# A fused Mamba-2 and MXFP4 layer on one core: the taps of C in front of the scan, the outputs at the end of the slot, a third buffer for C, and the sigmoid in the memory of the broadcast decays

## The chip, the cores and the metric

The kernel runs on one core of one Trainium2 chip. The metric is the device time of one execution, in microseconds (us). The core has five engines with instruction streams of their own, which run in order and wait for one another on semaphores: TensorE (PE; PEld is its weight load), VectorE (DVE), ScalarE (ACT), GpSimd (POOL) and SyncE (SP), which here issues nearly all DMAs.

## The reference

The input u is 2 sequences of 4096 tokens with 256 features. Two residual layers follow one another, each behind a layer norm:

```
xBCzA = layernorm(u) @ W_in.T                  # 256 x, 2048 B, 2048 C, 256 z, 32 A columns
xBC   = causal convolution of 4 taps over time, per channel, plus a bias
dt    = softplus(A);  decay per step exp(-dt)
# 32 heads of 8 channels, each with a state of 64:
state = state * decay + B x;   y = C . state + D * x     (in chunks, by matrix products)
u1    = u + (y * silu(z + z_bias)) @ W_out.T
out   = u1 + mxfp4_quant(layernorm(u1)) @ mxfp4_quant(weight).T + bias
```

## The kernel before

The 8192 tokens are cut into 16 blocks of 512. A block goes through 18 slots (`FRONT`, line 42), one for each of the 16 pairs of heads, one for x ("X", slot 10) and one for z ("Z", slot 14). The order on each engine is written out by hand; the `body` function of each engine is called once a block and runs over the slots. What a pair needs is spread over three slots, so in slot v three pairs are in work: the *front* pair of slot v, the *back* pair of slot v-1 and the *old* pair of slot v-2. The text calls the front pair of slot v "pair v", B(v) and C(v) its two tiles of 128 channels by 512 tokens.

The front of a pair, for B in bank `psB` and for C in bank `psC`:

- PE projects (`project`, 12 matmuls each), ACT makes the last tap with the bias (`conv_last`, line 1087, into the result buffer) and the third tap into `TAP` (`conv_next`, line 1095), DVE adds the first tap to the result and the second to `TAP` (`conv_first`, lines 504 and 507), POOL adds the two (`add_taps`, line 817). PE may project into a bank again when DVE has read it (semaphore step b1 or c1).

The back of a pair, once B and C are done:

- PE transposes B (`tokens`), ACT copies it (`b_tokens`, line 1100); PE makes the scores C.B (`scores`, line 1452), the states (`states`, line 1430) and the logarithms of the decays (`decays`, line 1441); ACT takes their exponential into `LM` (line 1105); DVE runs the recurrence over chunks (`scan`, line 515), writes the carry and multiplies scores by `LM` into `MM` (`masked`, line 526).

The old pair: PE multiplies C with the states and `MM` with x (`outputs`, lines 1468 and 1473, into `psY`), ACT copies `psY` to one of two `YSB` buffers (line 1111), and SP stores it to DRAM in two DMAs (`store_y`). `YSB` of pair v may be written when the stores of pair v-2 have landed (semaphores `st_y`).

In the kernel before, B and C of a pair lie in one tile `BC[e]`, e being the pair modulo 2. DVE's order in a slot is: taps of B(v), scan and `masked` of pair v-1, taps of C(v). PE's order is: projection of B(v), `tokens` v-1, `outputs` v-2, other work, projection of C(v), `scores`, `states`, `decays` of v-1, other work. ACT copies `outputs` between `b_tokens` and the C projection.

Beside the pairs, each slot holds a piece of the other layers: `u_transpose` (slots 0, 1), the projection of A (2), x transposed and copied (3, 13), weighing of x by POOL (`weighted`, line 833; slots 4, 15), the decays of the chunks (4, 12), `c_project` (9, 11) and `c_linear` (7, 17) with the layer norm and the quantization of the block before between them on DVE, ACT and POOL (`c_exponents` in slots 13 and 16, `c_binade`, `round_up`, `round_down` in slots 14 and 1 to 3), `a_exp` and `a_sigmoid` on ACT (15), and `load_c` on SP in slot 2, which loads a block's stored outputs and its decays, broadcast (`ECS`, half of tile `EU`), for POOL's `c_step` in slots 5 to 9.

## Time and profile before

| | before |
|---|---|
| median of 3 runs | 1936.96 us (1933.9 to 1942.21) |
| profiled execution | 1937.22 us, span 1935.4 us, granted clock 0.972 |
| PE busy | 1687.5 us (87%), 36194 matmuls |
| DVE busy | 1438.1 us (74%) |
| ACT busy | 1334.3 us (69%) |
| POOL busy | 1217.2 us (63%) |
| DMA | 92.98 MB, mean 48 GB/s |
| chain that ended last | PE 36%, DVE 23%, ACT 19%, POOL 8%, issue 8%, DMA 4% |

The first 74 us load and split the weights, the last 56 us finish the last block; between them lie 16 blocks. In the lists of instructions a row gives the start in us, the duration in us, the engine, the line, the operation with output and inputs, the number of instructions, and in brackets the idle time of that engine before it with what ended it. Ends of matmuls are modelled and overlap the next start, so lengths of slots are read from one start to another.

### The profile page before, as it was taken

Reading aid. Unit: us, or ns where it says so; the run is one execution under the profiler, and the core shown is the slowest. Engines: PE = TensorE matmul, PEld = TensorE weight load, DVE = VectorE, ACT = ScalarE, POOL = GpSimd, SP = SyncE. Lnnn points to the kernel's source line nnn. Section 1 sums busy time; section 2 is a strip of 40 time slices with the busy share of each in tenths; the row PEclk is TensorE's granted clock in tenths of the full one; section 3 lists DMA queues with packets and bytes.
Section 4 is the critical chain, followed back from the end, with each engine's and each line's share of the span. In section 5 each row is a group of like instructions: output and inputs, shape, how many; then the busy total and the mean of one; then the engine's idle time right before and its main releaser. Section 6 shows DMA issues by size and latency. Waiting matters only on the chain.

```text
span 1935.4 us, 83266 instructions
## 1 busy us (share of the span) xinstructions
PE 1687.5 (87%) x36194; PEld 1340.3 (69%) x36194; DVE 1438.1 (74%) x2623; ACT 1334.3 (69%) x2398; POOL 1217.2 (63%) x1208
## 2 busy tenths in 40 slices
PE   3888989999898999989899998989999898999872
PEld 2666767777676777767677776767777676777751
DVE  4776778786777878778787877878787787878662
ACT  5765777676767767677776767777676777767540
POOL 2454666757666675866667576666758666665643
PEclk8898999999999999999999999999999999999985
DMA  6000202121020211202021120202012020212101
GB/s 155 22 22 14 81 17 80 27 60 47 22 78 22 80 26 49 58 22 77 22 81 27 46 60 20 79 22 81 26 47 61 21 78 22 70 27 64 28 21 59
DMA packets 174052, 92.98 MB, mean 48 GB/s; under 512 B 78585, under 2 KB 169466, under 8 KB 173690
## 3 DMA queue, kind: packets, MB, share of 16 engines
q1 hardware_dynamic: 172420, 87.28, 16.3%
q8 instruction: 288, 4.72, 1.0%
q14 instruction: 74, 0.61, 0.1%
q10 hardware_dynamic: 1270, 0.38, 0.1%
HBM read 51.43 MB, written 36.18 MB: 45 GB/s over the span
## 4 chain that ended last, share of the span: by engine, by line
PE 36%; DVE 23%; ACT 19%; POOL 8%; issue 8%; DMA 4%; SPq 2%; ACTq 0%; DVEq 0%; POOLq 0%
PE ps L1398 19%; DVE TAP L507 5%; DVE BC L504 5%; ACT TAP L1095 5%; ACT BC L1087 4%; DVE MM L526 4%; PE ps L1381 4%; POOL BC L817 3%; PE ps L1452 3%; DMA yo_d<-YSB 3%; ACT LM L1105 3%; PE ps L1430 2%; PE ps L1518 2%; PE ps L1441 2%; PE ps L1468 2%
## 5 line engine op out<-in xcount | busy, mean ns | idle before, releaser
L817 POOL TENSOR_TENSOR BC<-BC,TAP 128x512 f32<-128x512 f32 x512 | 663.5, 1296 | 532.6 <-DVE TAP L507 528.1
L1398 PE MATMUL ps<-UT,WALL 128*128 128x260 f16 x6912 | 868.0, 275 | 90.9 <-DVE TAP L507 88.5
L1398 PEld LDWEIGHTS ps<-UT,WALL 128*128 128x128 f16 x6912 | 641.2, 98 | 230.3 <-DVE TAP L507 115.2
L1087 ACT ACTIVATE BC<-ps,PAR 128x512 f32<-128x512 f32 x512 | 397.9, 777 | 416.0 <-PE ps L1398 414.5
L504 DVE SCALAR_TENSOR_TENSOR BC<-ps,PAR,BC 128x512 f32<-128x512 f32 x512 | 381.6, 745 | 113.3 <-ACT TAP L1095 110.7
L507 DVE SCALAR_TENSOR_TENSOR TAP<-ps,PAR,TAP 128x512 f32<-128x512 f32 x544 | 403.5, 742 | 0.0
L1095 ACT ACTIVATE TAP<-ps,PAR 128x512 f32<-128x512 f32 x544 | 369.7, 680 | 0.2 <-POOL BC L817 0.2
L515 DVE TENSOR_TENSOR_SCAN SCR<-D,ps 128x144 f32<-128x144 f32 x256 | 115.8, 452 | 188.6 <-PE ps L1430 187.4
L526 DVE TENSOR_TENSOR MM<-ps,LM 128x512 f32<-128x512 f32 x256 | 176.6, 690 | 83.6 <-ACT LM L1105 83.5
L1452 PEld LDWEIGHTS ps<-BC 64*64 64x64 f32 x8192 | 144.7, 135 | 82.1 <-POOL BC L817 58.1
L1452 PE MATMUL ps<-BC 64*64 64x64 f32 x8192 | 179.3, 225 | 24.6 <-ACT YSB L1111 14.3
L1381 PE MATMUL ps<-CF,BC 128*128 128x128 f32 x1024 | 160.6, 280 | 15.4 <-ACT LM L1105 8.5
L1105 ACT ACTIVATE LM<-ps 128x512 f32<-128x512 f32 x256 | 153.3, 599 | 25.3 <-PE ps L1441 24.9
L1100 ACT ACTIVATE BTK<-ps 128x512 f32<-128x512 f32 x256 | 152.3, 595 | 4.4 <-PE ps L1381 2.4
L1381 PEld LDWEIGHTS ps<-CF,BC 128*128 128x128 f32 x1024 | 116.0, 142 | 37.8 <-POOL BC L817 17.3
L1468 PE MATMUL ps<-BC,SCR 128*16 128x64 f32 x4096 | 111.5, 226 | 15.0 <-DVE MM L526 11.5
L1430 PE MATMUL ps<-XW,BTK 128*32 128x32 f32 x8192 | 118.0, 199 | 0.3 <-ACT BTK L1100 0.3
L1468 PEld LDWEIGHTS ps<-BC,SCR 128*16 128x16 f32 x4096 | 70.8, 112 | 62.4 <-issue 62.3
L1441 PE MATMUL ps<-RM,RS 73*64 73x128 bf16 x2048 | 107.1, 226 | 1.0 <-issue 1.0
L1473 PE MATMUL ps<-MM,XD 128*32 128x64 f32 x4096 | 106.5, 220 | 0.0
L1430 PEld LDWEIGHTS ps<-XW,BTK 128*32 128x32 f32 x8192 | 89.4, 112 | 17.7 <-issue 0.4
L1111 ACT ACTIVATE YSB<-ps 128x192 f32<-128x192 f32 x256 | 86.0, 336 | 22.0 <-PE ps L1473 11.2
(152 smaller groups left out, 1932.9 us busy)
## 6 DMA issues: line engine op xcount, KB each, us to landing
yo_d<-YSB SPq DMA_DIRECT2D x256, 64.0 KB
...
yd_d<-YSB SPq DMA_DIRECT2D x256, 32.0 KB
...
YDO<-yo_d SPq DMA_DIRECT2D x128, 64.0 KB
...
```

Of the source, the lines that this page charges most:

```text
L504: v_.scalar_tensor_tensor(halves(dst), tap(src, 0), par[:, 0:1], halves(dst), ALU.mult, ALU.add).then_inc(f_dve.sem, 1)
L507: v_.scalar_tensor_tensor(t, tap(src, 1), par[:, 1:2], t, ALU.mult, ALU.add).then_inc(f_dve.sem, 1)
L526: v_.tensor_tensor(halves(MM[:, :]), psS, halves(LM[:, :]), ALU.mult).then_inc(m_dve.sem, 1)
L817: g_.tensor_tensor(dst, dst, TAP[tile][:, :], ALU.add).then_inc(f_pool.sem, 1)
L1087: a_.activation(halves(dst), tap(src, 3), ACT.Identity, bias=par[:, 4:5], scale=par[:, 3:4]).then_inc(f_act.sem, 1)
L1095: a_.activation(halves(TAP[tile][:, :]), tap(src, 2), ACT.Copy, scale=par[:, 2:3]).then_inc(f_act.sem, 1)
L1105: a_.activation(LM[:, :], psT, ACT.Exp).then_inc(b_act.sem, 1)
L1381: return nc.tensor.transpose(dst, src, (ident if idt is None else idt))
L1398: i = mm(dst, w[:, k, wp, :], utp[:, k, up, cols], start=n == 0, stop=n == KT * len(PARTS) - 1, skip_group_check=quadrant)
L1430: i = mm(psN3[jn * 32:(jn + 1) * 32, :, 1 + 2 * sub:3 + 2 * sub], BTK[:, sub, jn * 32:(jn + 1) * 32], XW[:, sub, base:base + 32].rearrange ...
L1452: i = mm(psS[half * Q:(half + 1) * Q, h, sub * Q:(sub + 1) * Q], BC[e][h * NS:(h + 1) * NS, 0, t:t + Q], BC[e][h * NS:(h + 1) * NS, 1, t:t ...
L1468: mm(psY[sub * 32:sub * 32 + 16, Q + half * Q:2 * Q + half * Q], SCR[:, j, :, 2 * sub + half], BC[e][:, 1, t:t + Q], start=True, stop=True)
```

## The change

1. DVE's taps of C(v) are issued ahead of scan and `masked` of pair v-1.
2. `outputs` of pair v-2 go to the end of the slot: on PE behind `decays`, on ACT the copy to `YSB` behind `LM`; `masked` of pair v-1 then waits until the `YSB` copy of pair v-2 is done, since those matmuls read the old `MM`. `scores` wait for the `YSB` copy of the pair before that and for the last `masked`.
3. B and C get buffers of their own, two for B (`BB`) and three for C (`CC`); ACT's last tap of C(v) waits for `outputs` of pair v-3 instead of v-2.
4. The memory for it comes from `ZS`, which becomes an alias of `ECS`. `load_c` waits for POOL's gate products (`gz`) of the block that follows.
5. On SP, `store_y` goes to the end of the slot, behind the loads of the rows, and `load_c` to the end of slot 1.

```
-                    if v >= 2 and FRONT[v - 2] not in ("X", "Z"):          # SP
-                        store_y(b, FRONT[v - 2], g0 + FRONT[v - 2])
-                    if v < 2 and c:
-                        store_y(b - 1, NP - 2 + v, g0 - 2 + v)
...
-                    if v == 2 and c:
-                        load_c(b - 1)
...
+                    if v >= 2 and FRONT[v - 2] not in ("X", "Z"):
+                        store_y(b, FRONT[v - 2], g0 + FRONT[v - 2])
+                    if v < 2 and c:
+                        store_y(b - 1, NP - 2 + v, g0 - 2 + v)
+                    if v == 1 and c:
+                        load_c(b - 1)
...
+                sync.wait_ge(a_pool.sem, a_pool.after("gz", min(b + 1, NBLK - 1)))      # load_c
...
-            def masked(g):                                                  # DVE
+            def masked(g, out_g):
+
                 dve.wait_ge(b_pe.sem, b_pe.after("s", g))
+                if out_g is not None:
+                    dve.wait_ge(y_act.sem, y_act.after("ysb", out_g))
...
-                    if has_back:
-                        scan(bb, back, gb)
-                        carry((back + 1) % NP, gb + 1)
-                        masked(gb)
                     if front == "X":
...
-                        conv_first(tv, 1, front, BC[front % 2][:, 1, :])
+                        conv_first(tv, 1, front, CC[(b * NP + front) % 3][:, :])
+                    if has_back:
+                        scan(bb, back, gb)
+                        carry((back + 1) % NP, gb + 1)
+                        masked(gb, out_pair(b, v))
...
-                    if has_out:                                             # ACT
-                        ob = b if v >= 2 else b - 1
-                        outputs(old, go, (ob * (NP // 2) + old // 2) * YST_DMAS)
...
-                        act.wait_ge(y_pe.sem, y_pe.after("y", g0 + front - 2))
-                        conv_last(tv, 1, front, BC[front % 2][:, 1, :])
+                        act.wait_ge(y_pe.sem, y_pe.after("y", g0 + front - 3))
+                        conv_last(tv, 1, front, CC[(b * NP + front) % 3][:, :])
                         conv_next(tv, 1, front)
                     if has_back:
                         decays(gb)
+                    if has_out:
+                        ob = b if v >= 2 else b - 1
+                        outputs(old, go, (ob * (NP // 2) + old // 2) * YST_DMAS)
...
-                    if has_out:                                             # PE
-                        outputs(bo, old, go)
                     first(v)
...
                     if has_back:
-                        scores(tb, eb, gb)
+                        scores(tb, eb, gb, out_earlier(b, v))
                         states(bb, back, gb)
                         decays(eb, hb)
+                    if has_out:
+                        outputs(bo, old, go)
                     second(v)
```

The order on DVE, slot 9 and the start of slot 10, before. `ps0` is the bank of B and `ps1` that of C; SCR is written by the scan, MM by `masked`:

```order
L504 SCALAR_TENSOR_TENSOR BC1<-ps0,PAR,BC1 128x512
L507 SCALAR_TENSOR_TENSOR TAP0<-ps0,PAR,TAP0 128x512
L515 SCALAR_TENSOR_TENSOR SCR<-D0,ps2 128x144
L520 TENSOR_SCALAR ps2<-SCR,CF 128x16
L526 TENSOR_TENSOR MM<-ps2,LM 128x512
L504 SCALAR_TENSOR_TENSOR BC1<-ps1,PAR,BC1 128x512
L507 SCALAR_TENSOR_TENSOR TAP1<-ps1,PAR,TAP1 128x512
L504 SCALAR_TENSOR_TENSOR XC1<-ps0,PAR,XC1 128x512
L507 SCALAR_TENSOR_TENSOR TAP0<-ps0,PAR,TAP0 128x512
L562 TENSOR_TENSOR XRB<-ps3,EU 128x512
```

and now:

```order
L514 SCALAR_TENSOR_TENSOR BB1<-ps0,PAR,BB1 128x512
L517 SCALAR_TENSOR_TENSOR TAP0<-ps0,PAR,TAP0 128x512
L514 SCALAR_TENSOR_TENSOR CC2<-ps1,PAR,CC2 128x512
L517 SCALAR_TENSOR_TENSOR TAP1<-ps1,PAR,TAP1 128x512
L525 SCALAR_TENSOR_TENSOR SCR<-D0,ps2 128x144
L530 TENSOR_SCALAR ps2<-SCR,CF 128x16
L539 TENSOR_TENSOR MM<-ps2,LM 128x512
L514 SCALAR_TENSOR_TENSOR XC1<-ps0,PAR,XC1 128x512
L517 SCALAR_TENSOR_TENSOR TAP0<-ps0,PAR,TAP0 128x512
L575 TENSOR_TENSOR XRB<-ps3,EU 128x512
```

The two instructions on `ps1` have moved ahead of SCR, ps2 and MM, in a plain slot as in slot 10.

The order on PE, slot 10 (the projections of x, `ps0` and `ps1` from UT1) and the start of slot 11, before. `ps3<-CF` is the transpose of B, the two rows of `outputs` read SCR and MM:

```order
L1398 MATMUL ps0<-UT1,WALL 128x260 x12
L1381 MATMUL ps3<-CF,BC1 128x128 x4
L1468 MATMUL ps2<-BC0,SCR 16x64 x8
L1473 MATMUL ps2<-MM,XD 32x64 x8
L1398 MATMUL ps1<-UT1,WALL 128x260 x12
L1452 MATMUL ps2<-BC1 64x64 x16
L1430 MATMUL ps2<-XW,BTK 32x16x2 x16
L1441 MATMUL ps3<-RM1,RS1 64x2x64 x8
L1398 MATMUL ps0<-UT0,WALL 128x260 x12
L1468 MATMUL ps2<-BC1,SCR 16x64 x8
```

and now:

```order
L1411 MATMUL ps0<-UT1,WALL 128x260 x12
L1394 MATMUL ps3<-CF,BB1 128x128 x4
L1411 MATMUL ps1<-UT1,WALL 128x260 x12
L1466 MATMUL ps2<-CC1,BB1 64x64 x16
L1443 MATMUL ps2<-XW,BTK 32x16x2 x16
L1454 MATMUL ps3<-RM1,RS1 64x2x64 x8
L1481 MATMUL ps2<-CC0,SCR 16x64 x8
L1486 MATMUL ps2<-MM,XD 32x64 x8
L1411 MATMUL ps0<-UT0,WALL 128x260 x12
L1531 MATMUL ps3<-WOT,YDO 128x256 x4
```

The rows with SCR and MM have moved from behind the transpose to behind RM and RS (`decays`).

The order on SP in slots 1 to 3, before. EU from ecs_d begins `load_c`, EU from the input ends it; RS and RM are the rows for `decays`:

```order
L329 DMA yd_d<-YSB0 8x16x64
L331 DMA yo_d<-YSB0 128x128
L320 DMA RS1<-cs_d 6x512
L322 DMA RM1<-cs_d 3x16x64
L347 DMA EU<-ecs_d 128x1x512 x2
L353 DMA YDO<-yo_d 128x1x128 x4
L355 DMA YDO<-yd_d 128x2x256
L353 DMA YDO<-yo_d 128x1x128 x4
L355 DMA YDO<-yd_d 128x2x256
L357 DMA EU<-in_L0_attn_u 128x4x256
L271 DMA LNU<-in_L0_attn_u 128x4x256
L329 DMA yd_d<-YSB1 8x16x64
L331 DMA yo_d<-YSB1 128x128
```

and now:

```order
L338 DMA yd_d<-YSB1 8x16x64
L340 DMA yo_d<-YSB1 128x128
L357 DMA EU<-ecs_d 128x1x512 x2
L363 DMA YDO<-yo_d 128x1x128 x4
L365 DMA YDO<-yd_d 128x2x256
L363 DMA YDO<-yo_d 128x1x128 x4
L365 DMA YDO<-yd_d 128x2x256
L367 DMA EU<-in_L0_attn_u 128x4x256
L329 DMA RS1<-cs_d 6x512
L331 DMA RM1<-cs_d 3x16x64
L280 DMA LNU<-in_L0_attn_u 128x4x256
L338 DMA yd_d<-YSB0 8x16x64
L340 DMA yo_d<-YSB0 128x128
```

The store of YSB0 that stood two rows of loads ahead of EU now stands behind EU, YDO, one pair of row loads and LNU; the row loads that stood ahead of EU stand behind it too.

## Rows read from the trace of the kernel before

**Rows 1.** Busy time by engine in one block's length: length, PE, PEld, DVE, ACT, POOL, clock
```profile
529.00:642.00 113.00, 102.57 (x2255) 81.76 (x2254) 87.12 (x160) 81.14 (x146) 75.24 (x76) 1.00 0.17 48
```

**Rows 2.** PE in order of time, first projection of a slot: slots 4, 7, 8, 9, 10
```profile
996.07 1.50 PE L1398 MATMUL ps<-UT,WALL 128*128 128x260 f16 x12
...
1015.35 1.49 PE L1398 MATMUL ps<-UT,WALL 128*128 128x260 f16 x12
...
1022.44 1.49 PE L1398 MATMUL ps<-UT,WALL 128*128 128x260 f16 x12
...
1027.68 1.50 PE L1398 MATMUL ps<-UT,WALL 128*128 128x260 f16 x12
...
1034.75 1.50 PE L1398 MATMUL ps<-UT,WALL 128*128 128x260 f16 x12
```

**Rows 3.** The same for slots 11, 13, 14, 17 and the next block's slot 4
```profile
1041.16 1.50 PE L1398 MATMUL ps<-UT,WALL 128*128 128x260 f16 x12
...
1052.96 1.50 PE L1398 MATMUL ps<-UT,WALL 128*128 128x260 f16 x12
...
1058.75 1.48 PE L1398 MATMUL ps<-UT,WALL 128*128 128x256 f16 x12
...
1076.19 1.50 PE L1398 MATMUL ps<-UT,WALL 128*128 128x260 f16 x12
...
1109.02 1.55 PE L1398 MATMUL ps<-UT,WALL 128*128 128x260 f16 x12
```

**Rows 4.** ACT and DVE in order of time, first work on slot 9's projection of B
```profile
1029.29 0.78 ACT L1087 ACTIVATE BC<-ps,PAR 128x512 f32<-128x512 f32 x1 [0.90 <-PE ps L1398]
...
1030.70 0.72 DVE L504 SCALAR_TENSOR_TENSOR BC<-ps,PAR,BC 128x512 f32<-128x512 f32 x1
```

**Rows 5.** DVE in order of time, first taps of C in slots 5 and 6
```profile
1009.94 0.74 DVE L504 SCALAR_TENSOR_TENSOR BC<-ps,PAR,BC 128x512 f32<-128x512 f32 x1
...
1015.61 0.74 DVE L504 SCALAR_TENSOR_TENSOR BC<-ps,PAR,BC 128x512 f32<-128x512 f32 x1
```

**Rows 6.** Groups of instructions by line: count | busy us, mean ns | idle before
```profile
L817 POOL TENSOR_TENSOR BC<-BC,TAP 128x512 f32<-128x512 f32 x512 | 663.5, 1296 | 532.6 <-DVE TAP L507 528.1
...
L507 DVE SCALAR_TENSOR_TENSOR TAP<-ps,PAR,TAP 128x512 f32<-128x512 f32 x544 | 403.5, 742 | 0.0
...
L526 DVE TENSOR_TENSOR MM<-ps,LM 128x512 f32<-128x512 f32 x256 | 176.6, 690 | 83.6 <-ACT LM L1105 83.5
...
L1111 ACT ACTIVATE YSB<-ps 128x192 f32<-128x192 f32 x256 | 86.0, 336 | 22.0 <-PE ps L1473 11.2 <-DMA yo_d<-YSB 10.7
...
L833 POOL TENSOR_TENSOR XW<-XD,WDT 64x512 f32<-64x512 f32 x64 | 68.6, 1071 | 4.9
```

**Rows 7.** PE in order of time: its waits in slots 6, 10, 11 and 12
```profile
1015.12 0.40 PE L1381 MATMUL ps<-IDB,XQ 128*128 128x128 bf16 x4 [0.86 <-ACT WDT L1163]
...
1039.80 0.41 PE L1452 MATMUL ps<-BC 64*64 64x64 f32 x13 [0.67 <-ACT YSB L1111]
...
1043.31 0.43 PE L1468 MATMUL ps<-BC,SCR 128*16 128x64 f32 x16 [0.64 <-DVE MM L526]
...
1050.17 1.50 PE L1398 MATMUL ps<-UT,WALL 128*128 128x260 f16 x12 [0.66 <-DVE TAP L507]
```

**Rows 8.** DVE in order of time: exponents of slot 13, first taps of slot 15
```profile
1062.57 0.67 DVE L581 TENSOR_REDUCE QE<-QX 128x16 f32<-128x512 f32 x1
...
1069.26 0.75 DVE L504 SCALAR_TENSOR_TENSOR BC<-ps,PAR,BC 128x512 f32<-128x512 f32 x1
```

**Rows 9.** SP's queue in order of time: `load_c` and what follows it
```profile
1104.28 1.22 SPq L347 DMA_DIRECT2D EU<-ecs_d  x2
...
1114.05 0.50 SPq L271 DMA_DIRECT2D LNU<-in_L_attn_u  x1
```

**Rows 10.** The chain that ended last: start, us, what
```profile
1115.25 4.78 DMA yo_d<-YSB
...
1882.92 1.69 DMA yo_d<-YSB
```

More of the change, by code:

```diff
@@ L112, in build @@
         VEA, RSTDA, NBA = sb("VEA", [P, NSUB]), sb("RSTDA", [P, NSUB]), sb("NBA", [P, NSUB])
-        BC = [sb(f"BC{e}", [P, 2, T]) for e in range(2)]
+        BB = [sb(f"BB{e}", [P, T]) for e in range(2)]
+        CC = [sb(f"CC{e}", [P, T]) for e in range(3)]
         TAP = [sb(f"TAP{i}", [P, T]) for i in range(2)]
@@ L149, in build @@
         ECS = EU[:, 0:2 * T].rearrange("p (c t) -> p c t", c=2)
+        ZS = ECS
         UC = EU[:, 2 * T:4 * T].rearrange("p (s d) -> p s d", s=NSUB)
@@ L241, in conv_turn, with out_pair, out_earlier @@
             return b * (NP + 1) + (v if v < 14 or last and v < 10 else v - 1) - (1 if last and v > 10 else 0)
+        def out_pair(b, v):
+            if v < 2:
+                return b * NP - 2 + v if b else None
+            return b * NP + FRONT[v - 2] if FRONT[v - 2] not in ("X", "Z") else None
+        def out_earlier(b, v):
+            for w in range(v - 1, v - 4, -1):
+                g = out_pair(b, w) if w >= 0 else out_pair(b - 1, SLOTS + w) if b else None
+                if g is not None:
+                    return g
+            return -1
         def first_block(b):
@@ L247, in pair_turn, with run_blocks @@
             return conv_turn(b, FRONT.index(j), last)
-        def run_blocks(engine, body):
+        def run_blocks(body):
             body(0, 0, c=False, tail=False)
             body(1, 1, tail=False)
-            if UNROLLED:
-                for b in range(2, NBLK - 2):
-                    body(b, b % 2)
-            else:
-                with engine.Fori(0, (NBLK - 4) // 2) as k:
-                    for p in range(2):
-                        body(k * 2 + 2 + p, p)
+            for b in range(2, NBLK - 2):
+                body(b, b % 2)
             body(NBLK - 2, 0, ln=False)
@@ L408, in _ @@
             load_rows(0, 0, 0)
-            run_blocks(sync, body)
+            run_blocks(body)
             store_y(NBLK - 1, NP - 2, NG - 2)
@@ L777, in _ @@
             carry(0, 0)
-            run_blocks(dve, body)
+            run_blocks(body)
             scan(NBLK - 1, NP - 1, NG - 1)
-            masked(NG - 1)
+            masked(NG - 1, NG - 2)
             c_binade(NBLK - 2, 1)
@@ L949, in body @@
                     elif front != "Z":
[L950 removed]
+                        add_taps(tv, 0, BB[front % 2][:, :])
                     if v == 4:
@@ L1026, in _ @@
             a_gate(0, 0, 1)
-            run_blocks(pool, body)
+            run_blocks(body)
             q_clip(NBLK - 2, 1)
@@ L1360, in _ @@
             act.wait_ge(w_par.sem, w_par.after("par", 4))
-            run_blocks(act, body)
+            run_blocks(body)
             b_tokens(NG - 1)
+            decays(NG - 1)
             outputs(NP - 2, NG - 2, (NG // 2 - 1) * YST_DMAS)
-            decays(NG - 1)
             outputs(NP - 1, NG - 1, (NG // 2 - 1) * YST_DMAS)
@@ L1443, in decays, with scores @@
                 i.then_inc(b_pe.sem, 1)
-            def scores(tv, e, g):
+            def scores(tv, e, g, out_g):
+                pe.wait_ge(y_act.sem, y_act.after("ysb", out_g))
+                pe.wait_ge(m_dve.sem, m_dve.after("m", g - 1))
                 pe.wait_ge(f_pool.sem, f_pool.after("c", tv))
-                pe.wait_ge(y_act.sem, y_act.after("ysb", g - 1))
                 for sub in range(NSUB):
@@ L1452, in scores @@
                             i = mm(psS[half * Q:(half + 1) * Q, h, sub * Q:(sub + 1) * Q],
-                                   BC[e][h * NS:(h + 1) * NS, 0, t:t + Q],
-                                   BC[e][h * NS:(h + 1) * NS, 1, t:t + Q], start=True, stop=True)
+                                   BB[e][h * NS:(h + 1) * NS, t:t + Q],
+                                   CC[g % 3][h * NS:(h + 1) * NS, t:t + Q], start=True, stop=True)
                 i.then_inc(b_pe.sem, 1)
             def outputs(b, j, g):
-                e = j % 2
                 if j == 0:
@@ L1468, in outputs @@
                         mm(psY[sub * 32:sub * 32 + 16, Q + half * Q:2 * Q + half * Q], SCR[:, j, :, 2 * sub + half],
-                           BC[e][:, 1, t:t + Q], start=True, stop=True)
+                           CC[g % 3][:, t:t + Q], start=True, stop=True)
                 for hh in range(2):
@@ L1715, in _ @@
             pe.wait_ge(ld_rc, N_RC * 16)
-            run_blocks(pe, body)
+            run_blocks(body)
             last = NBLK - 1
             tokens(pair_turn(last, NP - 1, True), 1, NG - 1)
-            outputs(last, NP - 2, NG - 2)
-            scores(pair_turn(last, NP - 1, True), 1, NG - 1)
+            scores(pair_turn(last, NP - 1, True), 1, NG - 1, NG - 3)
             states(last, NP - 1, NG - 1)
             decays(1, NG // 2 - 1)
+            outputs(last, NP - 2, NG - 2)
             pe.wait_ge(c_dve.sem, c_dve.after("out0", last - 1))
```

13 lines of the change are left out of this document (5 added, 8 removed).

## The prediction

> **What bounds the kernel now.** I read the page's busy shares first: PE leads with 87%, the other four lie between 63% and 74%, so no engine is full. The busy time of one block's length says the same in a form that can be multiplied: of 113.00 us PE works 102.57, DVE 87.12, ACT 81.14, POOL 75.24, all at full clock [rows 1]. So at most 113.00 - 102.57 = 10.4 us a block can be won before PE itself is the bound.
>
> Next I looked for where PE stands still, by the starts of the first projection of each slot. Slot 8 takes 1027.68 - 1022.44 = 5.24 us and has no wait in it; that is PE's own length of a plain slot. Slot 10 holds the same kinds of work and takes 1041.16 - 1034.75 = 6.41. Slots 4 to 6 take 19.28, 11 and 12 together 11.80, 13 takes 5.79, 14 to 16 take 17.44, and from slot 17 to the next slot 4 it is 32.83; the block's period is 1109.02 - 996.07 = 112.95 [rows 2, 3]. Slots 7 to 9 are full of matmuls.
>
> Third I looked at what ends PE's waits. They are small and end on different engines: ACT's copies, DVE's `masked`, DVE's taps of C [rows 7]. Behind the taps of C stands a loop over slots: taps of C(v-1) on DVE, POOL's add (1.30 us, rows 6), scores, states and decays on PE, ACT's exponential, `masked` (0.69, rows 6), and only then DVE may take the taps of C(v). From tap to tap that loop took 1015.61 - 1009.94 = 5.67 us [rows 5], 0.43 more than PE needs. The change cuts it open, since the taps of C(v) no longer stand behind `masked` of pair v-1.
>
> **The change part by part.** No instruction is added or removed; all that counts is order and waits. I followed one new block, slot after slot, with PE's lengths as above, a lag of 1030.70 - 1027.68 = 3.02 us from the start of a projection to DVE's first tap on it [rows 2, 4], and the means of the lines.
>
> *Slot 10: 1.17 us goes.* PE waited there for the bank of C and then 0.67 us for a `YSB` copy [rows 7] that stood on ACT behind a wait for POOL. Now the scores want the copy of the slot before, and the taps of C(9) are taken ahead of the scan. Next late is POOL's add of C(9), behind a norm's root and a gate product; by my sum it ends 0.3 us before the scores want it. So 6.41 becomes 5.24.
>
> *Slots 11 and 12: 0.9 goes.* The wait of 0.64 us for `masked` [rows 7] ends: the outputs of pair 9 now stand behind `c_project`. Of the 0.66 us in slot 12 for the taps of C(10) about 0.25 goes: on DVE statistics and a residual, and on ACT the normalization, still stand ahead of these taps. The bounds are 0.4 and 1.3, the last being both waits whole.
>
> *Slots 4 to 6: 0.45 goes of what waits there.* In slot 4 POOL weighs x (two instructions of 1.07 us, rows 6) between its adds of B(4) and C(4). DVE will be done with C(4) some 2 us sooner, but the add of C(4) cannot follow sooner than the B add and 2.14 us of weighing, and B is not made earlier. So the wait for DVE becomes a wait for POOL; 0.2 goes. In slot 6 PE waits 0.86 us for ACT's `WDT` [rows 7]. The outputs now lie between the decays and this wait, but the `YSB` copy (0.34, rows 6) stands ahead of `WDT` on ACT as well; 0.25 goes. Bounds: 0 and 1.8.
>
> *Slots 13 to 17 and 0: 0.25 goes.* From the start of the exponents to the first taps of slot 15 DVE takes 1069.26 - 1062.57 = 6.69 us [rows 8]: exponents, scan, `masked`, POOL's scaling and clipping, rounding. PE's projection in slot 16 waits for those taps. The change doesn't shorten this. It only swaps what stands ahead: before, `masked` of pair 11 and then C(12); now C(12), which waits in this slot behind ACT's normalization and its copies of x, and then scan and `masked`. I find the exponents starting within 0.3 us of where they did. The same chain comes again in slots 16 and 17, and the transposes in slot 0 wait for its end. Bounds: -1.0 and 2.5.
>
> *Slots 1 to 3, 7 to 9: nothing,* PE is full there.
>
> *The moved stores: 0.25 is lost.* `load_c` now starts once the stores of pair 15 have landed and, with the load of LNU, held SP for 1114.55 - 1104.28 = 10.27 us [rows 9]. The rows of pair 3 and the store of pair 0 stand behind it. A store issued behind these loads landed 4.78 us after its issue, against 1.69 on an empty queue [rows 10]. Added up from the copy of pair 15: about 0.7 of issue, 1.69, 10.27, about 1 for the rows, 0.7 and 4.78, together 19.1 us until `YSB` is free for pair 2. That copy is wanted three slots later; at the pace of slots 4 to 6 that is 19.28 us [rows 2]. So it is just in time or about one us late, and POOL's lateness in slot 5 covers most of it. Before, ACT lost 10.7 us to such stores in the whole run [rows 6], which is about the same, hence a small term. Bounds: a gain of 0.5, a loss of 4.
>
> The Trainium skill ("DMA: Bandwidth & Descriptors", section "Anatomy of one DMA") puts a transfer at about 2.0 us plus its bytes over 436 GB/s, a fit for the GpSimd path; that would be an estimate of 2.15 us for a store of 64 KB. The 1.69 us of the trace lies near it, the 4.78 us behind other loads far above it. By the page the store would be 2.6 us early, this term would be zero, and the time 1893 us.
>
> *The tail and the third buffer: nothing.* The third C buffer lets ACT's last tap go a slot earlier; ACT had no wait there that shows. The sigmoid's alias costs a wait of `load_c` for gate products that are done one slot ahead of it; if it had to wait, only SP stands behind it.
>
> Sum: 1.17 + 0.9 + 0.45 + 0.25 - 0.25 = 2.5 us a block, 40 us over 16 blocks (the first and the last lack some of it, 2 us at most). The profiled execution of 1937.2 us, which is the median of the runs to 0.3 us, becomes 1897.
>
> **The rivals.**
>
> *More of PE's idle time goes.* If the chain in slots 13 to 17 starts earlier, because scan and `masked` no longer block the taps, half of the 10.4 us could go: 5.2 x 16 = 83 us, 1854 us. For it: 17.44 us for slots 14 to 16, of which slot 15 has no back pair. Against it: the 6.69 us of chained small work, which is untouched.
>
> *No gain.* The waits of slots 10 to 12 come back in slot 13, where DVE has both C(12) and the exponents and ACT two more pieces, so that only 0.3 us a block is left: 1932 us. For it: slot 13 had no wait before (5.79 us) and now gets its input earlier without being able to hand it on. Against it: the chain starts from `c_project` of slots 9 and 11, which comes earlier too.
>
> *Slower: `masked` behind a store.* `masked` of pair v-1 now waits for the `YSB` copy of pair v-2, which waits for a landing. If the store of pair 0 lands later than about 20.5 us after the copy of pair 15, then in slot 4 ACT stops with everything behind the copy, DVE stops in `masked` with the taps of slot 5 behind it, and PE at the scores. Each us beyond that costs one. With a landing at 25 us, which two of the loaded landings of 4.78 in a row would give, the block loses 4.5 against a gain of 2.5: 2 x 15 = 30 us, 1967 us. The landing of 4.78 speaks for it, the sum of 19.1 against it.
>
> **How the numbers follow.** My forecast, 1897 with its own range of 1875 to 1918, gets 0.56; more gain 0.22; no gain 0.13; slower 0.09. What a measurement of this kernel tells from no change is about 0.5%, here 1927 to 1947. Faster by more than that: both first cases, 0.77 after a little of the forecast's edge is taken off; within 0.5%: 0.14; slower: 0.09. The range leaves out the upper part of the slower case and a third of the gain case: 1845 to 1932.
>
> **What would show it.** Right: slot 10 at 5.2 to 5.4 us; the waits of PE for taps of C rare; the period of a block near 110.4 us; in slot 5 PE waiting for POOL's add of C; in slots 13 to 17 the same chain on DVE, 6.7 us from exponents to taps; ACT's waits for `yo_d` at some 5 to 25 us in all. Wrong: slots 14 to 16 well under 17 us (more gain), or a wait of ACT at `YSB` of 2 us or more in slot 4 of each block (slower).

## The result, and the profile after

The changed kernel takes 1864.88 us (median of 4 runs, 1861.37 to 1866.58) against 1938.28 before (4 runs, 1933.90 to 1942.21): a ratio of 0.9615, 95% interval 0.9593 to 0.9637. The direction was right and the time lies in the wide range of 1845 to 1932, but below the forecast's own range of 1875 to 1918 and nearer to the rival's 1854 than to the 1897 forecast: the gain is 73 us where 40 were forecast. Ratios are always to the kernel before, run beside the kernel in question; where two changed kernels lie close, their ratios are compared.

First the busy times of one block, from the first projection of slot 4 to that of the next block's slot 4, before and after (length, then PE, PEld, DVE, ACT and POOL busy, and the clock; [rows 1] is another stretch of the kernel before, of about the same length):

```profile
996.07:1109.02 112.95, 102.96 (x2262) 82.13 (x2258) 87.64 (x160) 81.53 (x147) 75.68 (x76) 1.00 0.17 47
...
960.48:1068.76 108.28, 100.61 (x2263) 82.51 (x2258) 84.16 (x160) 81.70 (x147) 75.25 (x76) 1.00 0.18 50
```

The period fell from 112.95 [rows 2, 3] to 108.28 us. Sixteen times 4.67 us would be 75, so the gain of 73 lies in the steady blocks. Half of it is idle time of PE: 112.95 - 102.96 = 9.99 us before, 108.28 - 100.61 = 7.67 after, 2.32 less. The other half, 2.35 us, is PE's busy time, although it executes the same instructions. The forecast had taken that time as fixed.

Where the time went is read as it was before, from the first projection of a slot: slots 4, 7, 8, 9, 10, then 11, 13, 14, 17 and the next block's 4 (start and length in us; they answer to [rows 2, 3]):

```profile
960.48 1.50 PE L1411 MATMUL ps<-UT,WALL 128*128 128x260 f16 x12
...
979.33 1.49 PE L1411 MATMUL ps<-UT,WALL 128*128 128x260 f16 x12
...
986.32 1.49 PE L1411 MATMUL ps<-UT,WALL 128*128 128x260 f16 x12
...
991.46 1.50 PE L1411 MATMUL ps<-UT,WALL 128*128 128x260 f16 x12
...
998.33 1.50 PE L1411 MATMUL ps<-UT,WALL 128*128 128x260 f16 x12
...
1003.81 1.50 PE L1411 MATMUL ps<-UT,WALL 128*128 128x260 f16 x12
...
1014.25 1.50 PE L1411 MATMUL ps<-UT,WALL 128*128 128x260 f16 x12
...
1020.56 1.49 PE L1411 MATMUL ps<-UT,WALL 128*128 128x256 f16 x12
...
1036.54 1.50 PE L1411 MATMUL ps<-UT,WALL 128*128 128x260 f16 x12
...
1068.76 1.50 PE L1411 MATMUL ps<-UT,WALL 128*128 128x260 f16 x12
```

The differences of these starts, beside those of before, and PE's idle time in each stretch (its length less PE's busy time):

| slots | before | after | gain | PE idle before | PE idle after | forecast of the gain |
|---|---|---|---|---|---|---|
| 4 to 6 | 19.28 | 18.85 | 0.43 | 2.29 | 2.47 | 0.45, less 0.25 for the stores |
| 7 to 9 | 19.40 | 19.00 | 0.40 | 0 | 0 | 0 |
| 10 | 6.41 | 5.48 | 0.93 | 1.02 | 0.23 | 1.17 |
| 11, 12 | 11.80 | 10.44 | 1.36 | 1.43 | 0.40 | 0.9 |
| 13 | 5.79 | 6.31 | -0.52 | 0 | 0.60 | in the next line |
| 14 to 16 | 17.44 | 15.98 | 1.46 | 3.28 | 2.24 | 0.25 with 13, 17 and 0 |
| 17 to 3 | 32.83 | 32.22 | 0.61 | 1.97 | 1.74 | 0 for 1 to 3 |

Slots 4 to 6 show what the last columns are for. They gained 0.43 us, but not by waiting less:

```profile
996.07:1015.35 19.28, 16.99 (x407) 13.59 (x404) 14.45 (x26) 14.15 (x27) 14.78 (x18) 1.00 0.44 126
...
960.48:979.33 18.85, 16.38 (x409) 13.66 (x404) 14.88 (x26) 14.60 (x28) 15.20 (x18) 1.00 0.36 106
```

PE's idle time in them rose by 0.18 us, its busy time fell by 0.61. Busy time holds PE's own pace and waits too short to be listed, under the modelled ends of the matmuls; the two are not told apart here.

PE's waits in that block that matter below, in order of time (the bracket names the idle time and what ended it; slots 4, 5, 6, 12, 13, 16 and 0). They answer to [rows 7]:

```profile
965.85 0.41 PE L1454 MATMUL ps<-RM,RS 73*64 73x128 bf16 x8 [0.81 <-DMA RM<-cs_d]
...
970.95 0.69 PE L1466 MATMUL ps<-CC,BB 64*64 64x64 f32 x32 [0.90 <-POOL CC L830]
...
979.10 0.40 PE L1394 MATMUL ps<-IDB,XQ 128*128 128x128 bf16 x4 [0.68 <-ACT WDT L1176]
...
1011.45 1.50 PE L1411 MATMUL ps<-UT,WALL 128*128 128x260 f16 x12 [0.40 <-DVE TAP L517]
...
1018.61 0.69 PE L1466 MATMUL ps<-CC,BB 64*64 64x64 f32 x32 [0.60 <-POOL CC L830]
...
1031.07 1.50 PE L1411 MATMUL ps<-UT,WALL 128*128 128x260 f16 x12 [1.63 <-DVE TAP L517]
...
1047.65 0.66 PE L1394 MATMUL ps<-CF,LNU 128*128 128x128 f32 x4 [1.14 <-DVE XRB L629]
```

The waits for `masked` (0.64) and `YSB` (0.67) of before are gone. New are those for the rows (0.81) and for POOL's add in slots 5 and 13, and that for XRB is longer (1.14, before 0.56). By line groups, over the whole run (last figures: idle time before, and what ended it):

```profile
L1411 PE MATMUL ps<-UT,WALL 128*128 128x260 f16 x6912 | 871.5, 276 | 52.1 <-DVE TAP L517 50.3 <-DVE WALL L506 1.4 <-issue 0.3
...
L1466 PE MATMUL ps<-CC,BB 64*64 64x64 f32 x8192 | 178.3, 224 | 39.1 <-POOL CC L830 38.3
...
L1454 PE MATMUL ps<-RM,RS 73*64 73x128 bf16 x2048 | 106.4, 226 | 7.4 <-DMA RM<-cs_d 7.3
...
L539 DVE TENSOR_TENSOR MM<-ps,LM 128x512 f32<-128x512 f32 x256 | 174.6, 682 | 16.0 <-ACT YSB L1124 15.5 <-issue 0.2 <-PE ps L1394 0.2
```

`masked` (L539) waits 16.0 us instead of the 83.6 of [rows 6]: the loop over slots is open. ACT's `YSB` copies (L1124) wait 7.4 us for stores (10.7 before), so nothing stopped there.

### The profile page after: what moved, and what is told of

Same layout as the page of the kernel before. It is cut to its first block, busy times and chain, and to the rows that moved or that the text cites. A ratio compares the mean times of both kernels' runs of the same rounds, so it can differ in the third digit from the quotient of the medians.

```text
span 1864.8 us, 83282 instructions
## 1 busy us (share of the span) xinstructions
PE 1654.1 (89%) x36194; PEld 1348.9 (72%) x36194; DVE 1383.8 (74%) x2623; ACT 1335.8 (72%) x2398; POOL 1210.9 (65%) x1208
## 4 chain that ended last, share of the span: by engine, by line
PE 43%; DVE 20%; ACT 17%; POOL 10%; issue 6%; SPq 2%; DMA 2%; ACTq 0%; POOLq 0%; DVEq 0%
PE ps L1411 23%; DVE TAP L517 5%; PE ps L1466 5%; ACT TAP L1108 5%; PE ps L1394 4%; PE ps L1443 3%; DVE CC L514 3%; PE ps L1454 3%; ACT BB L1100 3%; PE ps L1481 3%; POOL BB L830 2%; POOL CC L830 2%; DVE BB L514 2%; ACT CC L1100 2%; DVE MM L539 2%
## 5 line engine op out<-in xcount | busy, mean ns | idle before, releaser
L830 POOL TENSOR_TENSOR BB<-BB,TAP 128x512 f32<-128x512 f32 x256 | 326.8, 1277 | 330.4 <-DVE TAP L517 326.5
L830 POOL TENSOR_TENSOR CC<-CC,TAP 128x512 f32<-128x512 f32 x256 | 326.2, 1274 | 141.1 <-DVE TAP L517 139.5
L1100 ACT ACTIVATE BB<-ps,PAR 128x512 f32<-128x512 f32 x256 | 199.5, 779 | 249.1 <-PE ps L1411 247.3
L514 DVE SCALAR_TENSOR_TENSOR CC<-ps,PAR,CC 128x512 f32<-128x512 f32 x256 | 191.9, 750 | 183.9 <-ACT TAP L1108 182.9
L514 DVE SCALAR_TENSOR_TENSOR BB<-ps,PAR,BB 128x512 f32<-128x512 f32 x256 | 191.8, 749 | 152.2 <-ACT TAP L1108 148.0
L1100 ACT ACTIVATE CC<-ps,PAR 128x512 f32<-128x512 f32 x256 | 200.5, 783 | 95.3 <-PE ps L1411 94.2
L1466 PEld LDWEIGHTS ps<-CC,BB 64*64 64x64 f32 x8192 | 145.4, 134 | 96.1 <-issue 96.0
L1466 PE MATMUL ps<-CC,BB 64*64 64x64 f32 x8192 | 178.3, 224 | 39.1 <-POOL CC L830 38.3
L539 DVE TENSOR_TENSOR MM<-ps,LM 128x512 f32<-128x512 f32 x256 | 174.6, 682 | 16.0 <-ACT YSB L1124 15.5
L1394 PE MATMUL ps<-CF,BB 128*128 128x128 f32 x1024 | 159.3, 279 | 4.6 <-POOL BB L830 3.9
L1394 PEld LDWEIGHTS ps<-CF,BB 128*128 128x128 f32 x1024 | 117.2, 142 | 20.0 <-POOL BB L830 8.9
```

The costliest lines, as they stand in the source:

```text
L514: v_.scalar_tensor_tensor(halves(dst), tap(src, 0), par[:, 0:1], halves(dst), ALU.mult, ALU.add).then_inc(f_dve.sem, 1)
L539: v_.tensor_tensor(halves(MM[:, :]), psS, halves(LM[:, :]), ALU.mult).then_inc(m_dve.sem, 1)
L830: g_.tensor_tensor(dst, dst, TAP[tile][:, :], ALU.add).then_inc(f_pool.sem, 1)
L1100: a_.activation(halves(dst), tap(src, 3), ACT.Identity, bias=par[:, 4:5], scale=par[:, 3:4]).then_inc(f_act.sem, 1)
L1394: return nc.tensor.transpose(dst, src, (ident if idt is None else idt))
L1466: i = mm(psS[half * Q:(half + 1) * Q, h, sub * Q:(sub + 1) * Q], BB[e][h * NS:(h + 1) * NS, t:t + Q], CC[g % 3][h * NS:(h + 1) * NS, t:t + ...
```

## The experiments

**Is opening the loop enough?** *e1* is the kernel before with DVE's order alone changed:

```
-  scan; carry; masked      (ahead of the taps of C)
   conv_first(tv, 1, ...)
+  scan; carry; masked      (behind them)
```

> The kernel before with one edit: DVE takes the taps of C(v) ahead of scan and masked of pair v-1; outputs stay in the middle of the slot, C keeps two buffers, SP and the sigmoid are as before. Loop theory (the whole gain of 73 us comes from taking the taps out of the loop over slots, which this edit alone does): 1865 to 1890 us, plain slots near 5.2 us. Rival (the swap needs the moved outputs): masked of pair v-1 now ends about 1.4 us later, and PE waits for it at the outputs in the middle of the next slot, some 0.5 us in each plain slot; 1920 to 1950 us, and the wait of outputs for MM, 11.5 us in the kernel before, rises above 60 us.

Measured: 2081.27 us, ratio 1.0738 (1.0712 to 1.0763). Neither time came near it, though the rival named the wait: the outputs wait 216.9 us for `masked` in the run. Outputs of two slots in a row on PE:

```profile
1046.51 0.43 PE L1468 MATMUL ps<-BC,SCR 128*16 128x64 f32 x16 [1.04 <-DVE MM L526]
...
1053.37 0.43 PE L1468 MATMUL ps<-BC,SCR 128*16 128x64 f32 x16 [1.05 <-DVE MM L526]
```

It is a new loop of 6.86 us. The outputs, still in the middle of the slot, wait for `masked`; the projection of C stands behind them on PE; the taps of C wait for that projection; and now `masked` of the next pair stands behind the taps. The swap by itself doesn't open a loop, it closes a longer one.

*e2* is the reverse: the changed kernel with DVE's old order.

> The changed kernel with DVE's old order (scan and masked of pair v-1 ahead of the taps of C(v)); outputs at the end of the slot, three C buffers, SP and sigmoid stay as changed. Loop theory: the loop is closed again and has the copy to YSB (0.34 us) in it besides, so tap to tap 5.9 to 6.2 us, 1940 to 1975 us, slower than the kernel before. Rival (the order on PE carries much of the gain: without outputs behind the transposes a plain slot of PE is 5.14 us instead of 5.24, 0.1 x 256 = 25 us): 1905 to 1920 us.

Measured: 1964.51 us, 1.0130 (1.0109 to 1.0151). The theory of the loop held:

```profile
L1411 PE MATMUL ps<-UT,WALL 128*128 128x260 f16 x6912 | 868.4, 275 | 148.1 <-DVE TAP L517 146.3 <-DVE WALL L506 1.4 <-issue 0.3
...
L539 DVE TENSOR_TENSOR MM<-ps,LM 128x512 f32<-128x512 f32 x256 | 176.8, 691 | 144.0 <-ACT YSB L1124 123.6 <-ACT LM L1118 17.7
```

`masked` waits for the `YSB` copy, which is late in the slot now, and the taps of C with PE's projection wait behind it. So the swap alone loses 143 us and all the rest without the swap loses 26; together they gain 73.

**Do the stores' place and the third buffer do anything?** *e3* is the changed kernel with SP's old order, *e4* the changed kernel with ACT's last tap of C tied as with two buffers:

```
e3:  - store_y(v - 2) behind load_rows, at the end of a slot; load_c at the end of slot 1
     + store_y(v - 2) ahead of load_rows; load_c in slot 2
e4:  - act.wait_ge(y_pe.sem, y_pe.after("y", g0 + front - 3))
     + act.wait_ge(y_pe.sem, y_pe.after("y", g0 + front - 2))
```

> The changed kernel with SP's old order (store_y at the start of a slot ahead of the row loads, load_c in slot 2). Theory of the prediction (the moved stores cost 0.25 us a block): 4 us faster, 1861 us; PE's waits for rows by DMA (7.3 us in all in the changed kernel) go, ACT's waits for stores stay at 7 to 15 us. Rival (the move pays: load_c in slot 1 keeps the store of pair 1 from falling behind it): 5 to 25 us slower, with ACT's waits for stores above 20 us. Third possibility: no difference beyond 0.3%.

> The changed kernel, but ACT's last tap of C(v) waits for outputs of pair v-2, as two C buffers would make it. If the third buffer matters: PE ends outputs of v-2 about 1.9 us after the projection of C(v), so taps of C, POOL's add and the release of the bank come 1.9 us later; 0.3 to 1 us a slot, 1930 to 2100 us, and ACT waits for PE line of outputs at its CC copy. If it doesn't (the prediction priced it at nothing): within 0.3% of 1864.9 us.

*e3* measured 1904.88 us, 0.9815 (0.9780 to 0.9849), 40 us more than the changed kernel and more than any of its three theories said. *e4* measured 2047.60 us, 1.0556 (1.0538 to 1.0574), as its first theory had it. In e3 PE waits longer for the rows of the decays: the burst of `load_c` stands in slot 2 again, and the rows of pair 4 behind it and a store. In e4 ACT's tap of C waits for the outputs, which now come last in the slot:

```profile
L1454 PE MATMUL ps<-RM,RS 73*64 73x128 bf16 x2048 | 108.0, 228 | 22.5 <-DMA RM<-cs_d 22.5
```

```profile
L1100 ACT ACTIVATE CC<-ps,PAR 128x512 f32<-128x512 f32 x256 | 199.2, 778 | 472.3 <-PE ps L1486 458.3 <-PE ps L1411 14.0
```

In e4 that wait is the only edit, so it is the cause. For e3 the profiled executions differ by 35.3 us (spans of 1900.1 and 1864.8): 15.2 are this wait (22.5 against 7.3), 5.7 are longer waits for POOL's add of C (44.0 against 38.3), and 14.1 are PE's busy time (1668.2 against 1654.1), at a lower granted clock. Two blocks of e3, each from one projection of A to the next:

```profile
526.32:635.03 108.71, 100.58 (x2259) 82.46 (x2258) 84.11 (x161) 81.29 (x147) 75.06 (x76) 1.00 0.18 50
...
1299.90:1413.23 113.33, 102.61 (x2258) 83.77 (x2257) 84.08 (x161) 81.32 (x147) 75.07 (x76) 0.97 0.17 48
```

In the second, PE stood still for 1.74 us at the add of C and, after scores and states, for 3.12 at the rows (until 1324.33), and from 1324 to 1327 the clock is 0.50, which is the lower of its two levels, 1.2 GHz. Nine of the twelve steady blocks of e3 have a mean clock of 0.97 or 0.98 and take 110.69 to 113.33 us; in the changed kernel two of twelve, with 109.87 and 109.73.

**What the new waits are worth.** Three kernels each take one wait of the changed kernel away. *e5* exchanges two steps of POOL (`c_root(b-1, 0)` from slot 12 to the end of slot 11, `h_skip(b, p, 1)` from there to slot 12). *e6* puts `h_weighted` of slot 4 behind the add of C(4). *e7* splits SP's burst:

```
-  if v == 1 and c: load_c(b - 1)
+  if v in (1, 2) and c: load_c(b - 1, (v - 1,))
...
-  if v == 2 and ln: load_u(b + 2)
+  if v == 4 and ln: load_u(b + 2)
```

> The changed kernel with two of POOL's steps exchanged: the first half's root (4 small instructions, 1.55 us from 1015.63) goes from the front of slot 12, where the add of C(11) stands behind it, to the end of slot 11, and the second multiplication by D (1.57 us) from the end of slot 11 to the end of slot 12. Theory A (a wait that PE shows is what the block loses): the add of C(11) starts at 1015.6 instead of 1017.18, the scores of slot 13 no longer wait 0.60, the block falls from 108.28 to about 107.7 and the time by 9 us, to about 1856. Rival B (that wait is beside a longer chain): ScalarE runs without a pause from 1015.85 to 1022, so the exponents at 1023.73 and the taps of slot 15 behind them stay where they are, the wait of 0.60 comes back in slot 16 (1.63 becomes about 2.2) and the time stays at 1865, within 3.

> The changed kernel with POOL's weighing of the tokens in slot 4 (2 instructions, 2.21 us, from 967.25) moved behind its add of C(4) (969.53). Theory A (in slot 5 POOL's order is what holds the scores): the wait of 0.90 on the add of C goes, the copy of the sums at 970.75 stays where it is, the block falls by 0.9 and the time by 14 us to about 1851. Rival B: the wait is passed on to the next one of the stretch, that of 0.68 on WDT in slot 6, which grows to 1.5, and the time stays at 1865, within 3.

> The changed kernel with SP's burst of 12 loads for the output stage in two: its first half stays at the end of slot 1, the second goes behind the rows of slot 2 (which start at 961.19 behind the whole burst now, and could at 959.95), and the load of the next input goes from slot 2 to slot 4. Theory A: the rows land before PE asks for them, the wait of 0.81 in slot 4 goes, no other comes, and the time falls by 12 us to about 1852. Rival B: what the burst no longer holds up, it holds up one slot later: the stores of y(0) start 2 us later, ScalarE's copies of the outputs wait for them longer (24 us in the whole run now), and the time is between 1865 and 1880.

Measured: e5 1865.18 us (0.9629, 0.9614 to 0.9643), e6 1868.67 (0.9647, 0.9632 to 0.9661), e7 1870.53 (0.9656, 0.9642 to 0.9671): no gain from any of them (the changed kernel: 0.9615). In e5 the wait of 0.60 in slot 13 went, and slots 14 and 16 still waited (0.28 and 0.24 in 14, the same 1.63 in 16). The time is the rival's; that the wait would come back in slot 16 was wrong. In e7 the wait for the add of C in slot 5 took over. In e6 most blocks look like the one below: PE waits in slot 6, for the adds of B(5) and C(5), and POOL's product `XQ` stands right ahead of the second:

```profile
970.14 0.69 PE L1468 MATMUL ps<-CC,BB 64*64 64x64 f32 x32 [1.75 <-POOL CC L832]
```

```profile
1410.37 0.66 PE L1394 MATMUL ps<-CF,BB 128*128 128x128 f32 x4 [0.39 <-POOL BB L830]
...
1411.37 1.05 POOL L943 TENSOR_TENSOR XQ<-QX,QE 128x512 bf16<-128x512 f32 x1
...
1413.78 0.69 PE L1466 MATMUL ps<-CC,BB 64*64 64x64 f32 x32 [1.43 <-POOL CC L830]
```

In e7 the waits of slots 4 and 5 together are 1.75 us, in the changed kernel 0.81 + 0.90 = 1.71. In five blocks of the changed kernel the rows are not late, and there the add of C alone makes PE wait 1.75 us (at 318.9, 427.1, 537.0, 862.7 and 1512.3). So the late rows only take up a part of a wait that POOL causes anyway. e6 does not shorten POOL's work either: what it takes from ahead of one add it puts ahead of the next, 0.39 + 1.43 = 1.82. (In the block from 949.35 the rows were late in e6, and PE waited 1.93 for them; over the run PE waits 7.1 us for rows, in the changed kernel 7.3.) Neither rival's mechanism came: in e6 the wait for WDT stayed 0.68, in e7 no copy of `YSB` waited for a store. That e7 is even 6 us longer goes with the clock: five of its twelve steady blocks have 0.98 and take 109.6 to 109.9 us, six, at a clock of 1.00, take 108.2.

**Why the chain of slots 13 to 15 became shorter.** In the kernel before, the chain of the first half had this step, while POOL ran its add of C (1062.73 to 1064.00):

```profile
1063.28 0.75 DVE L582 TENSOR_SCALAR QE<-QE 128x16 int32<-128x16 int32 x1
```

The same chain in the changed kernel, from the exponents of slot 13 to the first taps of slot 15, and then two steps of the second half (start, length):

```profile
1023.73 0.68 DVE L594 TENSOR_REDUCE QE<-QX 128x16 f32<-128x512 f32 x1
...
1024.44 0.17 DVE L595 TENSOR_SCALAR QE<-QE 128x16 int32<-128x16 int32 x1
...
1029.61 0.75 DVE L514 SCALAR_TENSOR_TENSOR BB<-ps,PAR,BB 128x512 f32<-128x512 f32 x1
...
1040.69 0.74 DVE L595 TENSOR_SCALAR QE<-QE 128x16 int32<-128x16 int32 x1
1041.47 1.19 DVE L596 TENSOR_SCALAR QE<-QE 128x16 int32<-128x16 int32 x1
```

The same kind of step takes 0.17 or 1.19 us. Beside the second pair POOL ran this:

```profile
1040.14 2.49 POOL L877 TENSOR_TENSOR GZ<-GZ,EU 128x512 f32<-128x512 f32 x2
```

*e8* moves these two gate products to slot 0:

```
-  if v == 16 and a: a_gate(b + 1, 1 - p, 0); a_gate(b + 1, 1 - p, 1)
+  if v == 0 and c:  a_gate(b, p, 0); a_gate(b, p, 1)
```

> The changed kernel with POOL's two gate multiplications (2.49 us) moved from the end of slot 16, where VectorE's small exponent steps run beside them, to slot 0, between the clip and the add of C. It tests the clash that the sum for slots 13 to 17 missed. Theory A (VectorE's small steps are long because POOL runs a multiplication of two tensors): the steps at L595 and L596 fall from 0.74 and 1.19 us to about 0.17, VectorE reaches the taps of slot 17 some 1.6 us sooner, the waits of 0.32 and 1.14 in slots 0 fall to under 0.3 together, and the time falls by about 18 us to 1847. Rival B (the length is the steps' own, or the gate does more harm in slot 0): the steps keep their length or the add of C of slot 0 comes late, and the time is 1865 or more.

Measured: 1860.01 us, 0.9606 (0.9590 to 0.9622). What lengthens the steps is shown; L596 in e8 (L595 has a mean of 174):

```profile
L596 DVE TENSOR_SCALAR QE<-QE 128x16 int32<-128x16 int32 x33 | 5.8, 175 | 1.1
```

L596 and L595 took 606 and 418 ns on average before that move; now none takes over 177. The size was missed: 5 us, not 18, and by the ratios even that is not clear of noise (the changed kernel: 0.9593 to 0.9637), though most blocks take 107.65 to 107.85 us instead of 108.28. The wait of 0.32 in slot 0 went, but that for XRB only fell to 0.98, since DVE then waited for ACT's tap of C ahead of it.

**Do the waits go together?** *e9* joins e6 and e7 and moves POOL's XQ product from slot 5 to slot 3. *e10* adds e5 and e8, and

```
ACT  slot 6:   a_weights (WDT)      end of the slot -> behind b_tokens
DVE  slot 15:  round_down("0")      from slot 14 -> behind the taps of B
DVE  slot 17:  c_out(b - 1, 0)      end of the slot -> between the taps of B and C
```

> The edits of e6_weigh_later and e7_load_split in one kernel, and POOL's product XQ of slot 5 (1.05 us) moved to the end of slot 3, where POOL idles 1.26 us. Each edit alone left the time where it was, since the other wait grew by what the first had lost: 1.93 on the rows where the weighing was moved, 1.75 on the add of C where the loads were split, against 0.81 and 0.90 in the changed kernel. Theory A (two chains of nearly one length lie beside each other in slots 4 and 5): with both edits the waits of these slots fall from 1.71 to under 0.3, the block by 1.5 or more and the time by 23 us, to about 1840. Rival B (a third chain of that length lies behind both, such as the taps of C on ScalarE and VectorE): a wait over 1 us stays in slots 4 to 6 and the time is 1855 or more.

> The last kernel with the edits of e5_pool_root and e8_gate_later and three small moves: ScalarE's copy of WDT from the end of slot 6 to its middle, VectorE's last rounding step of the first half (0.69 us) from slot 14 to behind the taps of B in slot 15, and its addition of the output layer's first half (0.68 us) from the end of slot 17 to between the taps of B and C. Theory A (each wait named by PE is now the only limit of its slot): of the waits of the changed kernel 0.81, 0.90, 0.68, 0.73 of 1.63, 0.32 and 1.14 go, 4.5 us of a block, and the time falls by 65 to 70 us to about 1797. Rival B (the chains behind them are again nearly as long): half of that returns as other waits and the time is 1820 to 1840.

Measured: e9 1851.90 us (0.9553, 0.9537 to 0.9569), e10 1832.97 (0.9458, 0.9443 to 0.9473). e9 gained 13 us, half of what theory A said: the waits of slots 4 and 5 are gone, but two others of 0.73 and 0.44 stand in slot 6. That lies between the theories. It doesn't show that the two edits, which gave nothing alone, do so together, since the moved `XQ` product is a third one. The waits of 0.73 and 0.44 stand where e6 had 0.39 and 1.43; the second is 0.99 shorter, and `XQ`, which stood ahead of that add, takes 1.05. So the trace points to `XQ`, moved into an idle time of POOL; no run has it alone. e10 gave half of its sum, as rival B said. POOL is what reappears; in e10 PE's longest waits of slots 6 and 1 are these (a third, of 0.43, is for the add of C in slot 6):

```profile
954.00 0.66 PE L1397 MATMUL ps<-CF,BB 128*128 128x128 f32 x4 [0.74 <-POOL BB L833]
...
1033.62 0.77 PE L1469 MATMUL ps<-CC,BB 64*64 64x64 f32 x32 [1.12 <-POOL CC L833]
```

*e11* cuts the weighing and the gate into their halves and lays the first halves into POOL's idle times of slots 3 and 17:

```
+  if v == 3:          weighted(1, 0, p)           ahead of the add of C
+  if v == 4:          weighted(1, 1, p)           behind the add of C
+  if v == 17 and a:   wait for fac1; a_gate(b + 1, 1 - p, 0)   ahead of the add of B
+  if v == 0 and c:    a_gate(b, p, 1)
...
```

> The last kernel with two of POOL's steps cut into their halves, since its trace names POOL in the waits that came new: 0.74 and 0.43 in slot 6 and 1.12 in slot 1. The first half of the weighing (1.1 us) goes into the 1.8 us that POOL idles ahead of the add of C in slot 3, the first half of the gate (1.25 us) into the 2.8 us that it idles in slot 17, behind VectorE's exponent steps. Theory A (POOL's queue is what holds PE there): these three waits go, the block falls from 106.29 by 2 us or more and the time by 30 us or more, to 1803 or less. Rival B (ScalarE's and VectorE's taps are nearly as late there): less than half goes, and the time is 1815 or more.

Measured: 1801.46 us, 0.9286 (0.9272 to 0.9299), as theory A said. Two of the three waits are gone, that of 0.43 is down to 0.25, and PE's wait for POOL at the scores falls to 13.2 us in the run (31.8 in e10, 38.3 in the changed kernel). This version beats both kernels, the changed one by 63 us. The longest wait left in its block is that for the taps in slot 16, 1.11 us.

**Where PE's own 0.1 us per slot comes from.** Slot 8 without any wait, before (its first projection starts at 1022.44, [rows 2]) and after (986.32 above):

```profile
1023.77 0.60 PE L1381 MATMUL ps<-CF,BC 128*128 128x128 f32 x4
1024.30 0.43 PE L1468 MATMUL ps<-BC,SCR 128*16 128x64 f32 x16
...
1024.89 1.50 PE L1398 MATMUL ps<-UT,WALL 128*128 128x260 f16 x12
1026.32 0.69 PE L1452 MATMUL ps<-BC 64*64 64x64 f32 x32
```

```profile
987.65 0.60 PE L1394 MATMUL ps<-CF,BB 128*128 128x128 f32 x4
988.08 1.49 PE L1411 MATMUL ps<-UT,WALL 128*128 128x260 f16 x12
989.51 0.69 PE L1466 MATMUL ps<-CC,BB 64*64 64x64 f32 x32
...
990.87 0.43 PE L1481 MATMUL ps<-CC,SCR 128*16 128x64 f32 x16
```

From the tokens' transposes to the outputs it is 1024.30 - 1023.77 = 0.53 us, from the same transposes to a projection 988.08 - 987.65 = 0.43. *e12* is the kernel before with the two calls exchanged on PE, outputs first, then tokens.

> The kernel before with one exchange on PE alone: in each slot the outputs stand ahead of the tokens' transposes and no longer behind them. It tests where the 0.1 us per slot comes from that the changed kernel gained where nothing waits. Theory A (PE loses 0.1 us whenever the fp32 transposes are followed by the narrow weights of the outputs): a plain slot falls from 5.24 to 5.14 and the idle time of the weight loads of the outputs (62.4 us, x256 of them with 16 each) to under 35; the time falls by 10 to 20 us, less than 0.1 for every slot, since some of it turns into waits. Rival B (the 0.1 belongs to the outputs themselves, or to the place in the middle of the slot): the plain slot stays at 5.24 and the time at 1938 or more.

Measured: 1956.02 us, 1.0078 (1.0061 to 1.0095). Theory A fell: the plain slot takes 1038.84 - 1033.55 = 5.29 us and not 5.14. Its slot 8:

```profile
1033.55 1.49 PE L1398 MATMUL ps<-UT,WALL 128*128 128x260 f16 x12
1034.98 0.43 PE L1468 MATMUL ps<-BC,SCR 128*16 128x64 f32 x16
...
1035.57 0.66 PE L1381 MATMUL ps<-CF,BC 128*128 128x128 f32 x4
1036.06 1.49 PE L1398 MATMUL ps<-UT,WALL 128*128 128x260 f16 x12
1037.48 0.69 PE L1452 MATMUL ps<-BC 64*64 64x64 f32 x32
```

The 0.10 us is not the transposes': a projection followed by the outputs takes 1.43, followed by transposes 1.33 (1023.77 - 1022.44). And a projection followed by the scores (64-wide weights) takes 1.42 to 1.43 in all three. What fits the three orders is that each passage from a block with 128-wide weights to one with narrower weights costs PE about 0.10 us. Before and in e12 there are two in a slot (in e12 the transposes behind the outputs also take 0.49 to the next projection instead of 0.43), in the changed kernel one, since its outputs follow the decays and not a wide block. The way back can cost too: beside those 0.49 us, `c_project` of slot 9 takes 1.83 us to the next projection behind the outputs (before) and 1.73 behind the transposes (after and in e12), which is why slots 7 to 9 gained 0.40 and not 0.30. All this is read from three orders and was not tested by itself. In e12 PE comes to the outputs sooner and waits there longer for `masked` (45.4 us in the run, 11.5 before), but nearly as much less for the taps (57.3, before 88.5): its idle time in the run is 248 us in both, and what is longer is its busy time, 1707.2 us instead of 1687.5.

## Why the prediction was right, and where it was not

- *The sum:* it is a sum of waits, 2.5 us a block, and PE's idle time fell by 2.32. That total was right, its parts less so. The step that failed is "with PE's lengths as above", that is, PE's own time taken as fixed: it fell by 2.35 us a block, about the 4.67 - 2.5 = 2.17 by which the sum fell short.
- *The loop over slots, slots 10 to 12:* right. PE's idle time there fell by 0.79 + 1.03 = 1.82 us against 1.17 + 0.9 = 2.07; the rest of the measured 0.93 + 1.36 is busy time. Slot 10 gave less because POOL's add of C(9), which the sum had ending 0.3 us early, was late after all (0.23); in slots 11 and 12 the two waits of 0.64 and 0.66 became one of 0.40, which is the 0.9 forecast.
- *Slots 4 to 6:* right in the sign named for it, PE waiting for POOL's add of C in slot 5; that 0.43 came where 0.45, or 0.20 with the stores, was forecast is chance. PE's idle time did not shrink, it grew by 0.18; 0.30 of the gain is three times the 0.10 of a plain slot. POOL works from 965.88 to the end of slot 6 without a listed pause, and moving its weighing only moves the wait (e6).
- *Slots 13 to 17 and 0, "the same chain of 6.7 us":* this step failed. From the exponents at 1023.73 to the first taps of slot 15 at 1029.61 it is 5.88 us, not the 6.69 of [rows 8]. The chain was no sum of fixed pieces: 0.58 of it was an exponent step stretched to 0.75 us beside POOL's add, which now comes at another time (0.17); e8 shows this clash at the second half. The other 0.23 were waits inside the chain. Its start behind slot 13 moved by 0.13 only (9.61 to 9.48 us), within the 0.3 forecast. So slots 13 to 16 gained 0.81 + 0.13 = 0.94: of the 1.46 in slots 14 to 16, 0.52 only give back what slot 13 lost. By its own sign of being wrong, "slots 14 to 16 well under 17 us", the forecast was wrong here (15.98).
- *Slots 1 to 3 and 7 to 9, "nothing, PE is full there":* this failed too. 0.40 us came in slots 7 to 9 alone, where PE never waits, because PE's own length of a plain slot, read as 5.24, is 991.46 - 986.32 = 5.14 in the new order. This is the clean part of the 2.35 us above: by an estimate from it, 14 slots of 0.10 and twice 0.10 at `c_project`, 1.6 of the 2.35 are PE's pace; the rest may be waits too short to be listed.
- *The moved stores, a loss of 0.25:* the sign is open, the alternative is worse. The burst does hold up the rows (0.81 in slot 4), but "POOL's lateness in slot 5 covers most of it" was right: without that wait the same time goes to the add of C (e7). The old order with the moved outputs costs 40 us (e3). ACT's waits for stores, 7.4 us, lie in the 5 to 25 named.
- *The third buffer, "nothing":* right only in that no wait of before went. Without it the new order costs 183 us more (e4: 2047.60 against 1864.88). It is a condition of the change, as the swap is; the stores' place is worth 40 of the 73 us, and without it the change still gains. The sigmoid's alias was not tested by itself; the trace lists no wait of SP for the gate products.
- *The rivals:* "more of PE's idle time goes" (1854, 0.22) named the right stage, 14 to 16, and its time was nearer than the forecast's; that is in part luck, since half of the gain is PE's busy time, which it did not have either, and its mechanism, that the chain starts earlier, gave 0.13 us a block: the chain got shorter. `masked` behind a store did not come.
